# A new instruction order in the attention stage of layer 2 of an eight-stage network

### Which function is being tuned?

```python
x = x + _L2_attn_ref(_layernorm(x, axis=-1), ...)
    # H, P = (16, 64)
    q = jnp.einsum('bsd,hpd->bhsp', x, q_w) + q_b
    k = jnp.einsum('bsd,hpd->bhsp', x, k_w) + k_b
    v = jnp.einsum('bsd,hpd->bhsp', x, v_w) + v_b
    scores = jnp.einsum('bhqp,bhkp->bhqk', q, k) / jnp.sqrt(jnp.float32(P))
    attn = jax.nn.softmax(scores, axis=2)
    ctx = jnp.einsum('bhqk,bhkp->bqhp', attn, v)
    concat = ctx.reshape(ctx.shape[0], ctx.shape[1], H * P)
    out = concat @ l_w.T + l_b
x = x + _L2_ffn_ref(_layernorm(x, axis=-1), ...)   # its weights are prepared beside the attention
```

### What was edited?

Only the order strings of class Attention2 change, for PE ("tensor"), DVE ("vector"), ACT ("scalar") and POOL ("gpsimd"); what each step computes, its buffers and its waits stay as they are. The letters are

```diff
--- before.py
+++ after.py
@@ -1877,32 +1877,34 @@
     }
     ORDER = {
         "tensor": (
-            "abbaacacabcbcabcacbacacbcdacdcabacbcdcbacdceacbbcdcdcbacdcebcdcbcdgcbcdebccbeefcdcdcbcabecbcdcacdcabacdcbcdcbe"
-            "cdcabcdebaccddccbbdcecdcbcbecdcdcbbcdcecdcbgebccddcceabbgcdcacdcbfeceacbgcdcdcabgecabcdcdcgbcdcbbdgcceegcbacdc"
-            "bacdcabacbdgccdgcbcdcfedccbeeaacbbbcdcdcdcabcdcebcaecdgcbbcdcaecdcabcdcdcbbcdcegbcdcdcbbgcdcdcecaebcdcdcbacbec"
-            "dcbacdcafbcebcdcdcecabbcdcdcbaceecabcdcdcbbcdcadcbacabcdcecbbcdcebcdcbcdgcbecdcedccbebdccdfbcdcacdcecgaaaeccgb"
-            "bdcdgcabcaebcbcddccdbbcdcecebcdcdcgbacdcdcbecgbbgcdceacdcdcbfcdcabecabcebacdcgdcbcdcdcbacebcdgcgbcdcgbecbecdcd"
-            "cbbcdcdaaccbbeecdcacdgcgaacbbcdcbcdcebcdcbcdcdcbgecdgcbcegbacecdcdcbbcdcbcdcebcdcbcdcdcbbcdcecbegcdcdcbgcebcdc"
-            "dcdcecdcecdedddee"),
+            "aaaaaaaabbbbccabbacccbccbcdcdcabcbecdcdcabcbedccdcacbbecdcdcabcbecdcdcabcbecdcdcfacbecbdcdcabcbecdcdcabcbecdcd"
+            "cabcbecdcdcabcbecdcdcabcbecdcdcggacbbcdcedcacbbecdcdcggfcabecbcdcdcabcbecdcdcggcabbcdcedccabbecdcdcggacbbcdced"
+            "ccabbecdcdcggacbbcdcedcabcbecdcdcfacbecbcddccabbecdcdcabcbecdcdcabcbecdcdcabcbecdcdcabcbecdcdcabcbecdcdcabcbec"
+            "dcdcfacbecbdcdcabcbecdcdcabcbecdcdcabcbecdcdcabcbecdcdcabcbecdcdcabcbecdcdcabcbecdcdcfacbecbdcdcabcbecdcdcabcb"
+            "ecdcdcabcbecdcdcabcbecdcdcabcbecdcdcabcbecdcdcabcbecdcdcfacbecbdcdcabcbecdcdcabcbecdcdcabcbecdcdcggggggggggggg"
+            "gggacbbecdcdcabcbecdcdcabcbecdcdcabcbecdcdcabcbecdcdcgggggbcbecdcdcbbcdcecdcbbcdcecdcbbcdcecdcbbcdcecdcbbcdcec"
+            "dcdcecdcdcecdedde"),
         "vector": (
-            "hhahiiaaccagaciicaciaccgiakcagckhicacaicacihcicghjcaakchchkciicjackichcihcchhccjighihkcjichhcjcilckciaccihcikc"
-            "agcacickcaijccikhcgckajihacchihcjcmickcijcjjcchikcgiccckciicincckjihccacickciajgciclaccjicjnkjcaikccigajcjjcnc"
-            "kmicjihccikncciacicacaicakccikncgcicglcciaacickjiciggcgkcgcagcicaciggckicjicjcajcamkcgckicgicgckicgcgicggcicic"
-            "ckgacicgcikccaiccaickalckiccigccaiccickacicciackmcgcicikaciaccakcicckiccicciciccikcgkcgicicclkcciaccakaacciicc"
-            "aciakcmcicicikcccgcciikcackcicicckiciccaccilcaickaickcacicicccikccacciickmckcciicicciakccacikcicacaaccicikccic"
-            "kciccgcickicckicaciccckicicckmcicicckiccicckiccicickicccgcckcckm"),
+            "hhaaaaaaaahhiiijiccajjjhahccihhcckihcjcjjjickicachhciickhcacjjjjhhhccikiccahhciickhhcacjjjcijckihcacjjjcjihcki"
+            "caclhciihckhcacjjjcjickicacmciickcacciickcacciickcacciickcnaccickiccaciickcncalcickiccacickiccncaickicmccackii"
+            "ccnacickicccackiiccnacgggggggggggckgciicacggickicggccalckiciggggccaggckiicgcacmickicggcacggickicgcacgickicgggc"
+            "acgckiiccacickiccacickiccaclickiccacickiccacmickiccacickiccacickiccacickiccacickiccacickiccaclickiccacickiccac"
+            "mickiccacickiccacickiccacickiccacickiccacickiccaclickiccacickiccacmickiccacickiccacgigckiccacickiccacickiccaci"
+            "ckiccacickicccickicccickicmccickicccickicccickicccickicccckccckm"),
         "scalar": (
-            "bbccbbcbccbcccbcocbcbccbcogccbbccgcobccbccoccbbccobcfcbccobcgcbccbcoccbcbgccbocgccbocbccocbcbccbcggoccbcobcgcb"
-            "ccbocbccoccbbccocbfcccbcocbcgbcccocbcbcobccbccgbcocbgccbccobccfgcgogbccbcbcbgcgoccboccbccbgbcoccccboccbcbocccb"
-            "cobcbcgcoccbccobcbccbcocfcbbcccocbccbcboccbcccobcbccobcccbcbcoccbcbccboccgbcobccbcofccbccoccbcbccobccbccbocbcc"
-            "occbcbcocbccgobcbcgbccoccbcfocbcbcgcbccbccgocobcbccbccobcbgcgccobcbccocbcbccocgcbcgcbcbcoccbccocgbbccboccbccco"
-            "bccbccobccbcbcocbccocbcbccobcbccgggcocccoccoo"),
+            "bbbbccbccbcccbcbcoccbbccoccbbccoccbbccoccbcbcoccbcbcofccbbccoccbcbcoccbbccoccbbccoccbbccoccbbccoccbcbcoccbbcco"
+            "fccbbcccocbcbccocbcbccoccbbccocbbcccoccbbccocbbccggggggggggggggggcocbcbccofccbbccoccbbccocbcbccocbcbccocbcbcco"
+            "cbcbccocbcbccocbcbccofcbcbccocbcbccocbcbccocbcbccocbcbccocbcbccocbcbccocbcbccofcbcbccocbcbccocbcbccocbcbccocbc"
+            "bccocbcbccocbcbccocbcbccofcbcbccocbcbccocbcbccocbcbccoggggggggggcbcbccocbcbccocbcbccocbcbccocbcbccogggggcbcbcc"
+            "ocbcbccocbcbccocbcbccocbcbccocbcbccocccocccoo"),
         "gpsimd": (
-            "kqkkpqkkkkggkggkkkkqkpkkggqkkkpgqgkqggkkkpggkggkgggggkgpkkgkggkkkgggpgkgkkkkkkkkgkkkkkkkkggkkkggkkkkkkpkkpkkkk"
+            "ppqpqkpkkqpkqkpkqpkgggkqpkkkkkggkkggkkggkkkkggkkkkggggggggggggkkgggggkgggggkkkkkkkkkkkkkkkkkkkkkkkkkkkkkkkkkkk"
             "k"),
         "sync": (
             "rr"),
     }
+
+

     def steps(self):
         units, later = range(8 * NB), range(2, NB)
```

### What does the profiler show before the change?

One profiled execution on the slowest core, in us unless ns is written; L12 is line 12 of the kernel. 1 busy time (PEld: TensorE's weight loads), 2 busy tenths in 40 slices (PEclk: granted clock), 3 DMA queues, 4 the chain that ended last, 5 costly groups with the idle time before them and its releaser, 6 DMA issues.

```text
span 1463.3 us, 23681 instructions
## 1 busy us (share of the span) xinstructions
PE 1397.1 (95%) x8567; PEld 676.6 (46%) x8601; DVE 1193.6 (82%) x2559; ACT 1106.8 (76%) x2072; POOL 283.5 (19%) x239
## 2 busy tenths in 40 slices
PE   5989999999989998999999999999999999999998
PEld 4653333332248975233333333343333335565796
DVE  7689858583369988999888988888888877999997
ACT  4578889898867733787888888888888886887545
POOL 6212000000023320211221111110111112233542
PEclk9999999999999999999999999999999999999999
DMA  4266556556310001000000000000000000000000
GB/s 110 35 153 173 149 146 157 145 146 154 116 55 1 1 1 73 1 1 1 1 1 0 1 1 1 1 1 0 1 1 0 1 30 1 1 9 8 9 15 23
DMA packets 43620, 63.13 MB, mean 43 GB/s; under 512 B 5360, under 2 KB 25072, under 8 KB 43120
## 3 DMA queue, kind: packets, MB, share of 16 engines
q1 hardware_dynamic: 43504, 61.62, 15.8%
HBM read 54.27 MB, written 7.34 MB: 42 GB/s over the span
## 4 chain that ended last, share of the span: by engine, by line
PE 69%; DVE 18%; POOL 4%; ACT 3%; issue 3%; DMA 2%; SPq 0%; ACTq 0%; DVEq 0%; POOLq 0%
PE ps L2002 16%; PE ps L1992 12%; PE ps L525 8%; PE ps L515 6%; PE ps L1971 5%; PE ps L2012 4%; DVE p6ac L2502 3%; PE ps L1981 2%; PE ps L534 2%; POOL WA L2182 1%; DVE p4mx L2046 1%; DMA p1GB<-gscr 1%; DVE X L213 1%; PE ps L2437 1%; POOL WA L2186 1%
## 5 line engine op out<-in xcount | busy, mean ns | idle before, releaser
L2085 ACT ACTIVATE p4E<-ps,p4mx,p4sc 128x512 f32<-128x512 f32 x512 | 393.9, 776 | 81.3 <-DVE p4mx L2048 78.2
L2046 DVE TENSOR_REDUCE p4mx<-ps 128x2 f32<-128x1024 f32 x256 | 312.2, 1219 | 77.7 <-PE ps L1992 76.3
L2002 PE MATMUL ps<-p4E,p4vn 128*64 128x512 f32 x1024 | 246.8, 604 | 0.5 <-DVE p4v L2039 0.3
L1992 PE MATMUL ps<-p4T 64*128 64x512 f16 x1536 | 208.1, 379 | 4.1 <-ACT p4E L2085 3.6
L2107 POOL TENSOR_TENSOR p4vn<-p4v,p4zs 128x512 f32<-128x512 f32 x64 | 66.8, 1043 | 541.9 <-DVE p4zs L2051 526.4
L752 ACT ACTIVATE p1g<-ps,WB 128x1024 f32<-128x1024 f32 x128 | 135.7, 1118 | 17.9 <-PE ps L515 17.8
L657 DVE SCALAR_TENSOR_TENSOR p1Pb<-ps,WB,p1GB 128x512 f32<-128x512 f32 x128 | 95.0, 748 | 66.5 <-PE ps L525 63.2
L1992 PEld LDWEIGHTS ps<-p4T 64*128 64x128 f16 x1536 | 54.9, 94 | 177.2 <-ACT p4E L2085 92.3
L515 PE MATMUL ps<-p1R,p1w1s 128*128 128x512 bf16 x478 | 124.5, 381 | 11.7 <-ACT xT L752 4.5
L525 PE MATMUL ps<-p1g,WB 128*32 128x512 f32 x512 | 125.7, 599 | 3.2 <-DMA p1GB<-gscr 3.1
L525 PE MATMUL ps<-xn,WB 128*32 128x512 f32 x256 | 124.8, 599 | 0.0
(11 more groups left out here) (369 smaller groups left out, 2511.9 us busy)
## 6 DMA issues: line engine op xcount, KB each, us to landing
p1GB<-gscr SPq DMA_DIRECT2D x128, 256.0 KB
p1R<-tscr SPq DMA_DIRECT2D x64, 128.0 KB, 4.9
tscr<-p1tp SPq DMA_DIRECT2D x24, 128.0 KB, 3.8
WA<-in_w SPq DMA_DIRECT2D x1, 2632.0 KB, 17.2
WB<-in_w SPq DMA_DIRECT2D x1, 2560.0 KB, 9.4
X<-in_x SPq DMA_DIRECT2D x8, 256.0 KB, 5.5
gscr<-p1gT SPq DMA_DIRECT2D x8, 256.0 KB, 5.5
out<-X SPq DMA_DIRECT2D x7, 256.0 KB, 2.3
```

The source lines that it names most:

```text
L1992: y = p.e.matmul(ps[:, at + hh, :], t[rows, q, 128 * j:128 * j + 128], t[rows, 2 + r, :], start=o == 0, stop=o == 2)
L2002: t = p.e.matmul(ps[64 * hh:64 * hh + 64, self.bank["ctx", n], :], vn[n % 2][:, j, 64 * hh:64 * hh + 64], E[2 * (n % 3) + hh][:, j, :], st ...
L2046: v.e.tensor_reduce(m, ps[:, at:at + 2, :], AX, ALU.max).then_inc(v.own.h, v.one())
L2085: a.e.activation(self.E[2 * (n % 3) + hh][:, j, :], ps[:, at + hh, :], ACT.Exp, bias=self.mx[i][:, j, hh:hh + 1], scale=pre.sc[:, 1, 0:1], ...
```

### How fast was the old version?

| what | before |
| --- | --- |
| time, median of 3 | 1467.49 us (1465.13 to 1473.07) |
| time of the profiled execution | 1465.13 us |
| its span in the trace | 1463.3 us |
| PE / DVE / ACT / POOL busy, share of the span | 95% / 82% / 76% / 19% |
| 860 to 920 us (inside the stage), 60 us: PE / DVE / ACT busy | 60.00 / 50.63 / 49.55 us |
| 585 to 590 us (start of the stage), 5 us: PE / DVE busy | 3.73 / 4.91 us |
| PE's granted clock over the span | 0.993 of full speed |

### What was expected?

PE was taken to bound the stage, without slack. 1467 us plus 81 us (76 for the copy stalls, 5 for the start and "ahead" runs) gave 1548 us, lowered to 1545 us because stalls may be partly hidden; range 1496 to 1572 us.

### What happened to the run time?

New time over old: 1.0052, so slower.

| | before | changed |
| --- | --- | --- |
| median (7 runs each, side by side) | 1469.24 us | 1477.49 us |
| range | 1465.13 to 1473.07 us | 1474.32 to 1480.40 us |
| ratio changed to before | | 1.0052, 95% interval 1.0033 to 1.0072 |
| span of the profiled execution | 1463.3 us | 1470.9 us |

The account below looks back on a forecast made before the run.

Parts of the forecast that it names:

- The main term: From unit 14 on, PE's last kq waits for ACT's context copy: about 1.7 us in some 45 units, +76 us.
- the ring of three banks: The last kq stands three ring uses behind the context product, so it waits for ACT's copy of it.
- the 3.2 us of a score's evacuation: A score that ended at 902.46 had its exponentials done at 905.66, 3.2 us later; the late copy stands behind them.
- the next context product in the last block: In the last block the next context product waits for the same ACT copy, by as much, about 1.7 us.
- The rival that no wait for a bank arises: Copies and maxima run earlier; about 5 us start idle goes: about 1462 us. Chances: within 0.5% 0.05, over 0.5% faster 0.04.
- forecast with 0.91: The whole kernel comes out slower by over 0.5%, chance 0.91.
- "Next to nothing to win": PE is busy 60.00 of 60 us from 860 to 920 us and no work is removed, so little can be won.
- The stage's start, 5 us with the "ahead" runs: Eight vproj ahead of the first score leave PE waiting for DVE; together with the runs of "ahead" steps, +5 us.
- The runs of "ahead" steps: They hold up exponentials once or twice; together with PE's wait at the stage's start, +5 us.

Follow-up runs that it names:

- the repeat: The changed kernel itself, unaltered, run once more beside the kernel before on the same chip: 1474.43 us against 1469.32 us, ratio 1.0044 (1.0026 to 1.0062).

### Why was the prediction wrong?

**What decided the time.** PE bounds this stage and does the same work in both orders: it is busy for 639.1 us in each, in the changed kernel with the slowed steps counted in. The new order cost 8.25 us (ratio 1.0052, 1.0033 to 1.0072) because PE is idle in the stage for 11.4 us instead of 5.1, all of the difference at its two ends, and because TensorE ran at half its clock behind such waits. By the traces this is +3.8 us of idle time in the first 60 us, +2.7 us in the last 60, and 3.1 us in the next stage, 2.5 of them where its first 20 us have a granted clock of 0.83 instead of 1.00; 1.9 us in the other direction arose ahead of the stage, where nothing was changed. In the middle, some 500 us, the two orders run alike: 0.8 us of idle time before and 0.5 us in the changed kernel, and 10.0 us for PE's steps of one unit in both.

**The main term: a stall per unit, wrong.** The prediction put ACT's copy of each context product behind the exponentials of the score that follows it, from the 15th unit on, and charged 1.7 us in some 45 units, 76 us. The step that failed is the reading of the order strings against each other. ACT's copy does move one score later there: the copy of unit n stands behind the exponentials of score 9 + 4n up to unit 13 and of score 10 + 4n from unit 14 on. But PE's context product moves with it, at the same unit and by the same one score; the prediction left it at 9 + 4n. Counted in both strings, the copy stands in the same place against its context product in all 64 units, ahead of the exponentials of the next score, and the trace shows it done 1.0 us before PE needs the bank. The size of the term was right for the order that was imagined: with ACT's copies put one score later in units 14 to 59 the kernel took 1553.06 us, with 41 waits of PE for the copy, 64.9 us together, 1.6 us each. Five waits more, 8.3 us, stood ahead of the next context product in the last block, as the prediction had it. So the ring of three banks and the 3.2 us of a score's evacuation were understood, and the premise was false. The rival that no wait for a bank arises was right in that, but not in its second half, a start without idle time and 1462 us: the idle time in the first 60 us rose from 4.26 to 8.10 us. That the kernel came out slower at all, as was forecast with 0.91, is mostly luck: 76 of the 81 us were a stall that does not occur.

**"Next to nothing to win": right.** PE was busy for 60.00 of 60 us in the middle of the stage in both orders.

**The stage's start, 5 us with the "ahead" runs: right in direction, part of it for another reason.** It cost 3.8 us of idle time and up to 1.6 us of slowed steps, so that the size came out near is in part luck. The first score starts 8.7 us after the stage's first matmul instead of 3.95, as eight value projections and four kq stand ahead of it, where there were three and two. PE waits for exponentials for 3.04 and 2.11 us, where its longest wait was 1.02 us. The prediction saw the value projections, but not the 24 layer-norm steps (4.8 us, before 5 steps and 0.9 us) that DVE, idle for 1.2 us in 26.5, does before the first context product. With the old order of the first third the idle time went back from 8.1 to 4.26 us. With the layer-norm steps alone put back, the first context product came at 24.8 us instead of 26.5 (before: 22.3); with the value projections alone put between the scores it came at 30.3 us, and with both at 26.8 us. So the start's loss lies in the joint order of that stretch on all engines, and no single step was shown to carry it. The runs of "ahead" steps, which were expected to hold up exponentials, cost nothing that the trace shows: PE's only wait of over 0.2 us from 60 us after the stage's start to its last 60 us is one of 0.44 us, for a transposed input from DVE.

**The stage's end: not foreseen.** PE waits 1.86 and 0.69 us for context copies. After the last score only three halves of a context product and two projections are left to cover that score's evacuation, where the old order kept four and three; that this is the reason is argued, not shown. Swapping the last projections away from this wait turned it into one of 2.74 us for the scaled values, and the time stayed where it was (ratio 1.0040, 1.0024 to 1.0055).

**The clock: not foreseen.** The granted clock fell from its upper level, 2.4 GHz, to 1.2 GHz right behind the waits at the start (0.50 from 594 to 597 us), and a score took 1.46 us instead of 0.82. The Trainium skill, "TensorE: Matmul & The Clock Gate", section "What's actually happening", tells of a gate that passes all or half of the clock's pulses, set by how busy the PE array has been of late; the trace agrees, with 1.00 and 0.50 as its levels in the trace, and a value between them only where a row takes in both. How large the second drop is varies between executions. Over the 20 us after the last projection the granted clock was 1.00 in the kernel before and the rest of the kernel took 248.5 us from there; at 0.91 it took 249.6 to 249.7 us (six traces with different orders), and at 0.83 it took 251.3 to 251.6 us (two traces). So the drop goes with 1 to 3 us. These traces of the clock have one limit: of the kernel before there is one, and its mean granted clock, 0.993, is near the top of what its executions show (47 of them, 0.987 to 0.994, mean 0.9905), so other executions of it have drops whose places are not known. The executions of the changed kernel have a mean of 0.9876 (ten) and, in the repeat, 0.9873 (nine), beside 0.9905 of the kernel before on the same chip. So the clock is lower by 0.003 on average with the new order, as far as the two traces stand apart. It is not the whole loss: with the old order of the first third the mean was back at 0.9902, and the ratio was still 1.0048.

**What stays open.** The kernel with the old first third has the old idle time at the start and no drop there, and yet a ratio of 1.0048 (1.0029 to 1.0066), between the two of the changed kernel (1.0052 and 1.0044). Its join brought 2.1 us of new waits, and its end was still the new one. No run had both ends repaired without new waits, so that the two ends make up the whole loss rests on the traces' sums, not on a time.

### What carries over to other kernels?

When two engines' programs are read against each other, count both of them up to the place in question: a shift in one string means nothing until the other has been counted past the same place. If the bounding engine is full in the middle of a stage, a new order has little to win there, and here it lost at the seams: look at what is due first, at what the busiest helper engine does before it, and at how much work is left to cover the last chain. Add to such waits the stretch at half clock that may follow them.

### What did the runs show of the hardware?

Waits of PE can cost more than themselves: behind waits of 3.0 and 2.1 us, with three steps of work between them, the granted clock was 0.50 in the rows from 594 to 597 us, where three steps took 1.6 us longer. The same queue order gave different drops in two executions (0.83 and 0.91 in the 20 us after the last projection). With the layer-norm steps late, and waits of 2.6 and 1.7 us in the same place, there was no drop there. In the kernel before, a wait of 2.42 us at the start of the next stage, with only one of 0.78 us near it, had none behind it either.

The queue of an engine that does not bound the whole is no free place for work that is due later. DVE is busy for 81% of the span, but for 28.2 of the stage's first 30 us (28.5 in the kernel before), and there 19 more steps, 3.9 us together, stand ahead of the first context product; with them moved back it came 1.7 us earlier. The Trainium skill, "TensorE: Matmul & The Clock Gate", in the table at its head, calls the queues of ScalarE, VectorE and GpSimdE strict in order; the trace agrees: with layer-norm steps put between the first two maxima, the second started at 9.6 us instead of 6.4.
